# TensorE's order in attention: the next pair's scores behind the projection and the transposes instead of ahead of them

## What was changed

In the even rounds 2 to 10, TensorE's scores of the next pair are moved from the head of the round to the place right ahead of the last pair's values. Before, a round went: scores, projection, transposes, (in round 4 also a projection of v,) values. Now it goes: projection, transposes, (projection of v,) scores, values. In round 6 there is no projection, and in the last image none after round 5. The orders of VectorE and ScalarE, the semaphores and the amount of work stay as they are.

```diff
                 for hd in range(HEADS):
-                    if hd and hd % 2 == 0 and hd < HEADS - 2:
-                        scores(b, hd // 2 + 1)
-                    elif hd == HEADS - 2 and not last:
-                        scores(b + 1, 0)
                     if hd < 2 * AHEAD:
                         (project_k if hd % 2 else project_q)(b, AHEAD + hd // 2)
                     elif hd > 2 * AHEAD and not last:
...
                         pe.wait_ge(v_ready, 4 * b + 2)
                         project_v(1, 1, 6)
+                    if hd and hd % 2 == 0 and hd < HEADS - 2:
+                        scores(b, hd // 2 + 1)
+                    elif hd == HEADS - 2 and not last:
+                        scores(b + 1, 0)
                     if hd and hd % 2 == 0:
                         values(b, hd // 2 - 1)
                     if hd < 2 and not first:
```

## The computation

```python
h = tokens(x)                                   # (4, 256, 192)
n = layernorm(h)
qkv = (n @ W_qkv.T).reshape(B, T, 3, 12, 64)
q, k, v = (qkv[:, :, i].transpose(0, 2, 1, 3) for i in range(3))
logits = einsum('bhtd,bhsd->bhts', q, k) * 8.0  # / SCALE, SCALE = 64 ** -0.5
att = softmax(logits, axis=-1)
o = einsum('bhts,bhsd->bhtd', att, v)
h = h + o.transpose(0, 2, 1, 3).reshape(B, T, 768) @ W_out.T
h = h + mixture_of_experts(layernorm(h))
```

## Where the time went without the edit

| what | value |
|---|---|
| time, median of 3 runs | 435.85 us (435.38 to 436.43) |
| the profiled execution, its own time | 436.02 us |
| its span in the trace | 433.9 us |
| PE busy | 378.5 us (87%) |
| PEld busy | 312.0 us (72%) |
| DVE busy | 242.6 us (56%) |
| ACT busy | 173.8 us (40%) |
| chain that ended last | PE 70%; DVE 11%; ACT 7%; issue 4%; DMA 3% |

### One profiled run, no edit

How to read it: one execution, slowest core, us unless ns; L and a number is a source line. 1 busy time by engine, 2 the same in 40 slices (tenths; PEclk the granted TensorE clock), 3 DMA queues, 4 the chain that set the end, 5 groups by cost and what they waited for, 6 DMA issues and landing times.

```text
span 433.9 us, 6953 instructions
## 1 busy us (share of the span) xinstructions
PE 378.5 (87%) x2390; PEld 312.0 (72%) x2390; DVE 242.6 (56%) x679; ACT 173.8 (40%) x462; POOL 146.4 (34%) x129
## 2 busy tenths in 40 slices
PE   0697896999999999997997889959999999999980
PEld 0443675777877877875885668939989989989970
DVE  2500656885785687489447799414357457457110
ACT  1152235787578578577244211003223223223220
POOL 6777092003462241000030045402453453451421
PEclk9998569999999999999989999969999999999996
DMA  8961000002454000000000012176434834812201
GB/s 189 362 228 7 1 1 2 1 2 74 135 205 167 0 0 0 1 2 0 2 2 1 0 49 74 62 214 251 110 136 118 251 123 132 250 12 68 24 9 14
DMA packets 14825, 35.53 MB, mean 82 GB/s; under 512 B 3729, under 2 KB 10369, under 8 KB 13521
## 3 DMA queue, kind: packets, MB, share of 16 engines
q1 hardware_dynamic: 8656, 24.73, 17.1%
q0 software_dynamic: 6144, 10.48, 9.8%
HBM read 27.48 MB, written 7.75 MB: 81 GB/s over the span
## 4 chain that ended last, share of the span: by engine, by line
PE 70%; DVE 11%; ACT 7%; issue 4%; DMA 3%; SPq 2%; POOL 1%; ACTq 0%; POOLq 0%; DVEq 0%
PE bank L906 11%; PE bank L496 7%; PE bank L674 5%; PE bank L500 5%; PE bank L497 5%; PE bank L498 5%; PE bank L499 5%; PE bank L658 4%; PE bank L646 4%; PE bank L759 4%; PE bank L547 2%; PE bank L834 2%; DMA trash_no<-in_trash_no 1%; ACT prob L1011 1%; SPq L303 1%
## 5 line engine op out<-in xcount | busy, mean ns | idle before, releaser
L1091 ACT ACTIVATE gate<-bank 128x320 f32<-128x320 f32 (+1 forms) x60 | 28.3, 471 | 87.9 <-PE bank L500 87.8
L1403 DVE TENSOR_TENSOR he<-gate,bank 128x320 f32<-128x320 f32 x48 | 23.4, 488 | 61.2 <-ACT gate L1091 61.2
L906 PE MATMUL bank<-w2e,he 128*128 128x192 f32 (+1 forms) x288 | 50.0, 330 | 2.0 <-issue 1.1
L461 POOL DMA_INDIRECT out_tokens<-ye,wn x24 | 36.6, 1525 | 38.6 <-ACT ye L1124 30.1
L906 PEld LDWEIGHTS bank<-w2e,he 128*128 128x128 f32 (+1 forms) x288 | 43.5, 172 | 6.9 <-issue 4.9
L1011 ACT ACTIVATE prob<-bank,negmax 128x256 f32<-128x256 f32 x96 | 44.6, 473 | 7.9 <-DVE negmax L1274 7.9
L1274 DVE TENSOR_REDUCE negmax<-bank 128x2 f32<-128x512 f32 x48 | 33.0, 687 | 12.4 <-PE bank L646 12.2
L359 POOL DMA_INDIRECT g<-in_x,idx_s x32 | 31.1, 972 | 10.3 <-issue 9.4
L471 POOL TENSOR_SCALAR we<-raw 128x3072 fp32r<-128x3072 f32 x6 | 16.5, 2756 | 51.8 <-PE bank L500 45.2
L658 PE MATMUL bank<-ident,prob 128*128 128x128 f32 x192 | 30.3, 281 | 3.2 <-ACT prob_t L1020 3.0
L496 PE MATMUL bank<-xd_hi,we 128*128 128x320 f32 x96 | 30.9, 322 | 1.8 <-DVE xd_lo L1516 1.8
(11 more groups left out here) (226 smaller groups left out, 878.0 us busy)
## 6 DMA issues: line engine op xcount, KB each, us to landing
raw<-in_w SPq DMA_DIRECT2D x8, 1536.0 KB, 6.9
w2e<-in_w SPq DMA_DIRECT2D x6, 576.0 KB, 5.4
slots_in<-empty POOLq DMA_DIRECT2D x4, 645.0 KB, 3.9
xd<-slots_in SPq DMA_DIRECT2D x8, 258.0 KB, 5.0
raw<-in_w POOLq DMA_DIRECT2D x4, 384.0 KB, 3.5
w2e<-in_wqkv SPq DMA_DIRECT2D x1, 1152.0 KB, 7.2
wq_rest<-in_wqkv SPq DMA_DIRECT2D x1, 1152.0 KB, 9.8
w2e<-in_w POOLq DMA_DIRECT2D x2, 576.0 KB, 5.6
```

Of the source, the lines that this page charges most:

```text
L461: nc.gpsimd.indirect_dma_start(out=out, out_offset=bass.IndirectOffsetOnAxis(ap=wn[0:rows, par, s, 1:2].bitcast(I32), axis=0), in_=ye[0:ro ...
L906: t = mm(bank[0:rows, 2 + (3 * par + s) % 2, 0:D], he[:, m, s * P:s * P + rows], w2e[:, par, m], start=(m == 0), stop=(m == FM - 1))
```

## Measured

Slower: a run takes 6.6% more time than it did.

The changed kernel took 464.33 us (median; 462.73 to 466.72) against 436.14 us of the kernel before beside it: a ratio of 1.0658, 95% interval 1.0620 to 1.0696, so 28.2 us slower. The profiled execution took 466.72 us, with a span of 464.6 us against 433.9.

The account below looks back on a forecast made before the run. TensorE sets attention's pace, busy 31.82 of 33.00 us, its order hiding the other engines' replies. Added waits of 4 us an image, less in the last, sum to 15 us on its path: 451 us, range 442 to 460.

Parts of the forecast that it names:

- Step 1: Attention rounds 2, 4 and 8: TensorE waits some 1.1 us for the key's projection, about 0.7 more than before.
- Step 2: Steady image: waits in rounds 2 to 10, some 3.2 us, plus 0.8 behind the key's projection in round 8; together 4 us.
- the 0.7 us: Round 6: transposes wait some 0.7 us for a normalization that stands behind the new maximum on VectorE.
- Step 3: First and last image: 4 us an image, less in the last, which projects little; 15 us in all.
- The rival of the forecast: Attention: earlier projection and transposes release TensorE's waits, ScalarE's shorter queue hides the replies: 432 us; chance of faster 0.04.

## Review

### Why the prediction was wrong

**The direction was right, the size was not.** I forecast 15 us more (451 us, 442 to 460), and the change cost 28.2 us (464.33 us). That the shorter distance between the scores and what waits for their replies would cost time was right. What failed was the size of the terms: the images at the two ends took 8.3 and 8.4 us more, where I had 4 and 3, a middle one 5.5, where I had 4, and neither ScalarE's queue nor the clock was in any term.

**The main cause of the measured outcome.** VectorE and ScalarE work through their queues in a fixed order, and what TensorE needs next stands there behind their work on the newest scores. Before, TensorE started the next scores ahead of the projection and the transposes of the round, which wait for replies to the scores before, so the replies overlapped with them. The change puts the next scores behind that work, and with this two loops close. The loop through VectorE: scores, maximum, normalization, rest of the query, the key's projection, maximum and normalization of the second head, rest of the key, the next query's projection, transposes, next scores. The loop through ScalarE: scores, maximum, exponentials, the copy of the transposes that frees their only bank, next transposes, next scores. In both the transposes stand ahead of the scores, and it is they that cost most: with the scores moved behind the projection but kept ahead of the transposes the kernel took 442.96 us, 21 us less than the change; with the scores behind the transposes alone, ahead of the projection, it took 463.55 us, all of the loss. That the second works through ScalarE's queue is shown too: with the copy of the transposes put ahead of the exponentials the same order took 449.08 us, and TensorE's waits for that copy fell from 19.9 to 4.0 us. In a middle image, which took 35.5 us before and 41.0 after the change at the full clock, the kernel with the scores behind the transposes alone took 40.8, and the changed order with ScalarE's copy put first 39.6. So what is left with one of the two chains loosened is still 5.3 or 4.1 of the 5.5 us.

**Step 1, from the scores to the key's projection: right in kind, near in size, with a row misread.** I said that VectorE's reply, 3.15 us before, would no longer be covered and that TensorE would wait 1.1 us, 0.7 more than the 0.38 it waited already. It became 2.82 us (124.10 to 126.92) with a wait of 0.82, and the projections behind the scores of rounds 4 and 8 wait 0.82 too. But the 0.38 us were idle time of the weight load alone. The reply itself ended 2.78 us behind the start of the scores, and TensorE came to the projection after 3.15 us by its own work. So the whole 0.82 is new, where I had 0.7.

**Step 2, the rest of a steady image: mis-sized.** I forecast 4 us an image (the parts that I named, three times 0.7, then 0.7, 0.2 and 0.8, add up to 3.8) and it was 5.5; with the change in the two middle images alone the kernel took 445.90 us, 10.5 us more. TensorE's waits grew by 4.9 us an image (1.2 to 6.1), its busy time by 0.5. In round 6 the 0.7 us came true, but for another reason: the wait went from 0.68 to 1.36 us, and it is for ScalarE's copy, behind two exponentials and the copy of the next image's input, and not for VectorE's normalization. In round 7 I had nothing, and the transposes waited 0.6 us for the same copy. Ahead of round 4 I took a projection of v to cover the rest of the key; it left 0.39 us, and another projection of v, of some 1.0 us, now stands itself ahead of that round's scores. In round 8 I had 0.8 us and it was 0.56. ScalarE's queue was in no term of the sum, and I named it only as what might make the change faster. With its copy put first the changed kernel took 456.51 us, 7.8 us less.

**Step 3, the images at the ends: this term failed most.** I gave the first image 4 us and the last 3, since it projects little. They took 8.3 and 8.4.

In the first image TensorE's waits for the two engines grew by 6.6 us (3.2 to 9.8), and its busy time by 1.7, at a clock of 0.92 instead of 0.95. VectorE carries extra work there, statistics of the tokens, some of it in between the links of the loop: it is busy 27.8 of 34.7 us in the first image and 24.9 of 35.5 in the second. Before, that was hidden; in a closed loop it adds to a turn: the projection behind the scores of round 4 waits 1.53 us there and 0.82 in a middle image. This is read from the traces, and no run takes that work away.

In the last image VectorE has no more work than in the middle (25.0 of 34.6 us), and TensorE's waits for the two grew by only 3.7 us (2.8 to 6.5), but its busy time grew by 4.8, and that is the clock, which I had put at nothing. Behind two waits of 1.18 us (to 216.99) and 1.53 us (to 219.82) the granted clock fell: it was 0.78 from 217 to 221 us and 0.50, the level of 1.2 GHz, from 221 to 233 us, with waits of 0.5 to 0.8 us between bursts; four matmuls of transposes took 1.06 to 1.09 us instead of 0.60 to 0.63. With small extra matmuls in those waits the clock stayed at 1.00, 2.4 GHz, and the image took 40.13 instead of 42.92 us, so 2.8 us of its 8.4 go with the clock in these two executions, and 5.6 stay at the full clock, where I had 3. In the times, 462.69 against 464.33 us, the difference is inside the intervals. The Trainium skill, page "TensorE: Matmul & The Clock Gate", section "What's actually happening", says that the reduced clock is the default and activity releases it; the two traces agree (0.50 and 1.00).

**The rival of the forecast.** The change would have been faster, 432 us, if the earlier projection released TensorE's waits for the rest of the query (5.2 us in attention) and ScalarE's shorter queue hid the replies. Those waits grew from 5.7 to 15.1 us over the kernel, and ScalarE's idle time ahead of exponentials from 7.9 to 47.0 us: its queue was not shorter, it was empty and then late.

**My theory after the result fell in part.** I held that the projection ahead of the scores is what costs and gave 455 us to scores behind the projection alone. They cost 7.5 us, not 19. The waits in the changed trace had misled me: the projections' are the longest (15.1 us), but with the projection taken from ahead of the scores and the transposes left there, the wait moved to the transposes (19.9 us) and the time stayed (463.55 us). Here the two loops, of about equal length (40.8 and 39.6 us an image with the other loosened), hid each other, and the wait is booked on whichever TensorE comes to first.

**What stays open.** The parts, each taken from the change alone, don't add: projection away 0.8 us, transposes away 21 us, exponentials out of ScalarE's loop 7.8 us. In a middle image the loops hide each other, so how the 28.2 us divide between the two is not a number that these runs give. That each loop exists and suffices for several microseconds is shown, as is that the transposes (with the projection of v of round 4, which moved with them and was not tried alone) carry most of it.

The Trainium skill, page "Perfetto Trace Analysis", section "Matmuls", says that independent matmul groups should rotate through different PSUM banks, so that their evacuation overlaps the next group. All projections of queries and keys here go through one bank, and all transposes through another; both of TensorE's largest waits in attention are for such a bank. No run here gives them a second one.

### What to carry to other kernels

When work moves in one engine's order, follow the reply of every other engine back to that place, through its own queue, until the loop closes or opens; the time of a turn of the loop, and not the sum of busy times, is what the engine then needs. Start what has the longest reply first, ahead of whatever waits for a reply. A wait table names the wait that is met first, so a second chain of the same length shows only once the first is removed: test each with a run.

### What the runs showed of the hardware

I had not expected the granted clock to be at half (0.50 from 221 to 233 us) in a stretch of the last image whose waits are of 0.5 to 0.8 us, behind two of 1.18 and 1.53 us. The length of the waits alone does not tell the two levels apart: images in the middle with waits of 0.2 to 1.4 us stayed at 1.00, and so did the first image around two waits of 1.53 and 1.57 us (1.00 from 85 to 95 us and from 95 to 135). With 26 small matmuls (52 instructions in the trace) placed in the waits of the last image it read 1.00 over all of its 40.13 us. What decides between the levels stays open.
